# Routed experts with slots on partitions in the first layer, a scatter of 512 tokens in one product, and a sum held turned

## The chip, the cores and the metric

The kernel runs on one core of a Trainium2 chip. The metric is the device time of one execution in microseconds (us). Engines are named as in the profile: PE (TensorE), DVE (VectorE), ACT (ScalarE), POOL (GpSimd) and SP (the queue that issues most DMAs).

## The reference

A decoder of two layers over 2 x 256 tokens of 128 features: self-attention, cross-attention and an expert layer in each, each followed by a layer norm. The change is in the last expert layer (64 experts, 6 of them for each token, hidden size 88), to which a shared expert of hidden size 176 is added:

```python
scores = jax.nn.softmax(xf @ gate_w.T, axis=-1)
_, idx = jax.lax.top_k(scores + gate_b, K)
...
xb = jnp.zeros((E, CAP, D), xf.dtype).at[se, pos].set(xf[tok], mode='drop')
h = jax.nn.silu(jnp.einsum('ecd,eid->eci', xb, w1)) * jnp.einsum('ecd,eid->eci', xb, w3)
yb = jnp.einsum('eci,edi->ecd', h, w2)
...
y = jnp.zeros_like(xf).at[tok].add(contrib * wf[:, None])
z = jax.nn.silu(xf @ ws1.T) * (xf @ ws3.T) @ ws2.T
return (y + z).reshape(shape)
```

with E = 64 experts, K = 6, CAP = 64 slots per expert, D = 128, T = 512 tokens. Then x = layernorm(x + that).

## The kernel before

All arithmetic of the routed experts but the gathering is in float32. Each engine runs its own program; the order within an engine is the order written in its block, and semaphores tie the engines together.

The last expert layer works in three parts. First the router picks experts and gives each chosen (token, expert) a slot. Then eight products per eight slots gather the tokens: XBT[feature, expert, slot] (L1101). Then comes the loop over 32 pairs of experts, `pair(t, r)`, written once for PE, ACT and DVE and called by `run_pairs`: the first four and the last rounds written out, the others in a hardware loop (`Fori`) of four rounds a turn.

Round t works on three pairs at once:

- DVE makes PW (L1830, `weights`), 128 tokens x 4 tiles x 128 slots of two experts: the one-hot PH of token and slot times the token's weight, for pair t + 1.
- PE turns it by four transposes (L1116) into a bank of PSUM, and ACT copies it into PM, a ring of four (L1396): slots on partitions, 512 tokens in a row. This is for pair t.
- PE does the first layer of pair t (L1122): four products, each with a weight matrix w1 or w3 of one expert (128 x 88) as the stationary operand and the expert's 64 slots as moving columns. The result has the hidden units on 88 partitions. ACT takes Silu of the w1 half (GG, L1400), DVE multiplies by the w3 half (HG, L1844).
- PE does the second layer of pair t - 1 (L1132): for each expert 64 columns of HG stationary, w2 with 128 columns moving, the two experts on the two column halves of the array. ACT copies the result to YS (L1406): slots on partitions, features in a row.
- PE scatters pair t - 2 (L1138): for each of four token tiles, 128 columns of PM stationary and YS moving, added up in one bank, O_BANK, tokens on partitions.

A float32 product shows in the trace as two instructions, a transpose as one. O_BANK begins with the shared expert's second layer (L1091: eight products over four token tiles and two halves of the hidden units) and holds the whole sum at the end; DVE then adds X (L1850) and the last norm follows. Expert weights come through a ring of four places (w13r, w2r), which SP refills once the second layer of the pair that used the place is done (L461, L463).

`turned` and `turned_out` count turns of 128 x 128 tiles on PE and their copies on ACT; before the loop both stand at 14. `half(R, b)` is the part of R of sequence b. Y_BANK is bank 7, which the loop before doesn't use.

Of the kernel before, what the change touches and what calls it, by code (L numbers as in the profile page):

```python
# [14 lines left out]
P = 128  # L15
B, T, S2 = 2, 256, 512
N = B * T
NT = N // P
# [58 lines left out]
def decoder(nc, x, ctx, mask_x0, mask_x1, consts, halfs, cols, rows, gate_rows, lora, w_a0, w_x0, wq_t_x0, wo_x0, null_kv,  # L77
            gate0, w_e0, w_a1, w_x1, w_out, gate1, w13_e1, w2_e1, ws13, ws2, out):
    with ExitStack() as stack:
# [152 lines left out]
        GG = sb("GG", [F1, 2, 2 * CAP])  # L232
        HG = sb("HG", [F1, 2, 2 * CAP])
# [133 lines left out]
        def run_pairs(eng, pair, ahead=0):  # L367

            for t in range(RING):
                pair(t, t)  # L370
            with eng.Fori(1, PAIRS // RING - ahead) as i:
                for r in range(RING):
                    pair(RING * i + r, r)
            for t in range(PAIRS - RING * ahead, PAIRS + 2):
                pair(t, t % RING)

        def known(t):
            return isinstance(t, int)
# [13 lines left out]
        class e1:  # L392
# [17 lines left out]
            hidden = sem("e1_hidden")  # L410
            silu = sem("e1_silu")
# [155 lines left out]
        def _(pe):  # L567
# [521 lines left out]
            for t in range(NT):  # L1089
                for k in range(2):  # L1090
                    nc.tensor.matmul(ps[:, O_BANK, t * P:(t + 1) * P], ZH[:, k, t * P:(t + 1) * P], ws2_sb[:, k, :],  # L1091
                                     start=(t == 0 and k == 0), stop=False, skip_group_check=True)
# [14 lines left out]
            def pair(t, r):  # L1107


                p = r % 2  # L1110
                if not known(t) or t < PAIRS:
                    pe.wait_ge(e1.pw, t + 1)
                    if not known(t) or t >= 2:
                        pe.wait_ge(e1.pm, t - 1)
# [3 lines left out]
                    if not known(t) or t >= 2:  # L1118
                        pe.wait_ge(e1.hg, t - 1)
                    pe.wait_ge(ring_full[r], X0_FULL + (((t - r) * (32 // RING) + 32) if not known(t) else 32 * (t // RING + 1)))  # L1120
                    for k in range(4):
                        last = nc.tensor.matmul(ps[0:F1, 2 + p, k * CAP:(k + 1) * CAP], w13r[:, r, 2 * (k % 2) + k // 2, :],  # L1122
                                                XBT[:, ds(2 * t + k % 2, 1), :].rearrange("p e s -> p (e s)"),
                                                start=True, stop=True)
                    last.then_inc(e1.hidden, 1)
                if not known(t) or 1 <= t < PAIRS + 1:
                    q, rr = 1 - p, (r - 1) % RING
                    pe.wait_ge(e1.hg, t)
                    if not known(t) or t >= 3:
                        pe.wait_ge(e1.ys, t - 2)  # L1130
                    for k in range(2):
                        last = nc.tensor.matmul(ps[k * CAP:(k + 1) * CAP, 4 + q, 0:P], HG[:, q, k * CAP:(k + 1) * CAP],  # L1132
                                                w2r[:, rr, k, :], start=True, stop=True)
                    last.then_inc(e1.y, 1)
                if not known(t) or t >= 2:
                    pe.wait_ge(e1.ys, t - 1)
                    for k in range(NT):
                        last = nc.tensor.matmul(ps[:, O_BANK, k * P:(k + 1) * P], PM[:, (r - 2) % RING, k * P:(k + 1) * P], YS[:, p, :],  # L1138
                                                start=False, stop=False, skip_group_check=True)
                    last.then_inc(e1.added, 1)  # L1140

            run_pairs(pe, pair)


        @block.scalar
        def _(act):
# [243 lines left out]
            def pair(t, r):  # L1390
                p = r % 2
                if not known(t) or t < PAIRS:
                    act.wait_ge(e1.pw_t, t + 1)
                    if not known(t) or t >= 4:
                        act.wait_ge(e1.added, t - 3)
                    nc.scalar.copy(PM[:, r, :], ps[:, p, :]).then_inc(e1.pm, 1)  # L1396
                    act.wait_ge(e1.hidden, t + 1)
                    if not known(t) or t >= 2:
                        act.wait_ge(e1.hg, t - 1)
# [517 lines left out]
```

## Time and profile before

| | us |
|---|---|
| median of 3 runs | 489.15 |
| the runs | 486.34, 489.15, 489.35 |
| the profiled execution | 485.93 |
| its span, first to last instruction | 484.1 |
| of it, the loop over pairs, first transpose to the add of X | 396.83 to 477.34 |

The span is what the trace shows; the profiled execution's time is 1.8 us longer, for what lies around it. Both stand at the lower end of the runs. Mean granted clock of TensorE over the span: 0.969 of full speed.

### The profile page before, as it was taken

The numbers are of one execution on the slowest core, as the hardware profiler recorded it, in microseconds if no ns is written. First come the engines' busy times: TensorE is split into PE (matmuls) and PEld (weight loads), VectorE is DVE, ScalarE is ACT, GpSimd is POOL, SyncE is SP. The second block draws the span as 40 slices with busy tenths as digits, with TensorE's granted clock in tenths as the row PEclk, the third lists the DMA queues.
The fourth block names the chain that finished last, engine by engine and source line by source line (L and its number), as shares of the span: only waits on it lengthen the run. The fifth ranks groups of instructions, "written<-read, shape, count | busy, mean of one in ns | idle before, by whom it ended". The sixth has DMA issues, their size and how long they took to land.

```text
span 484.1 us, 10149 instructions
## 1 busy us (share of the span) xinstructions
PE 436.9 (90%) x3526; PEld 312.6 (65%) x3526; DVE 264.9 (55%) x885; ACT 264.4 (55%) x673; POOL 128.6 (27%) x170
## 2 busy tenths in 40 slices
PE   5999988799899997998999799999986899999994
PEld 4666654466565564656888667765653448999993
DVE  1566627644655536555576646385644935555542
ACT  2469764574665726546134567678862264444441
POOL 4000015688788657780030100100000000000000
PEclk9889999799999999999999899999997999999999
DMA  8910000001001030000000000000000003333320
GB/s 263 361 74 2 2 16 18 16 19 33 18 18 32 18 107 1 1 0 1 2 0 1 2 1 3 2 1 2 1 1 1 1 1 114 111 105 102 106 89 22
DMA packets 15228, 20.23 MB, mean 42 GB/s; under 512 B 2163, under 2 KB 14027, under 8 KB 14931
## 3 DMA queue, kind: packets, MB, share of 16 engines
q1 hardware_dynamic: 14147, 19.18, 12.1%
q10 hardware_dynamic: 1040, 0.52, 0.4%
q8 instruction: 24, 0.39, 0.3%
q14 instruction: 17, 0.14, 0.1%
HBM read 19.43 MB, written 0.26 MB: 41 GB/s over the span
## 4 chain that ended last, share of the span: by engine, by line
PE 74%; DVE 13%; ACT 6%; issue 5%; DMA 1%; POOL 1%; POOLq 0%; SPq 0%; DVEq 0%; ACTq 0%
PE ps L1138 7%; PE ps L615 6%; PE ps L752 6%; PE ps L778 6%; PE ps L603 5%; PE ps L638 5%; PE ps L766 4%; PE ps L1122 4%; PE ps L740 4%; DVE region L1562 3%; PE ps L1116 3%; PE ps L1101 3%; PE ps L917 3%; PE ps L1132 2%; PE ps L906 2%
## 5 line engine op out<-in xcount | busy, mean ns | idle before, releaser
L527 POOL TENSOR_SCALAR region<-region,XI 128x512 f32<-128x512 f32 x60 | 93.2, 1565 | 28.1 <-DVE XI L1572 28.1
L493 POOL TENSOR_TENSOR rstd<-ve,mhalf 128x2 f32<-128x2 f32 (+1 forms) x17 | 13.0, 764 | 305.9 <-DVE ve L1426 305.9
L1562 DVE CUSTOM_DVE_ANT_0 region<-ps,negpad,SN 128x512 f32<-128x512 f32 x64 | 45.4, 748 | 32.5 <-PE ps L752 32.5
L1162 ACT ACTIVATE region<-region,NM 128x128 f32<-128x128 f32 (+1 forms) x128 | 47.7, 450 | 7.1 <-DVE NM L1461 4.1
L1172 ACT COPY region<-ps 128x384 f32<-128x384 f32 (+1 forms) x96 | 38.2, 449 | 19.5 <-PE ps L615 19.3
L766 PE MATMUL ps<-cs,region 128*128 128x128 f32 x256 | 34.6, 279 | 14.6 <-DVE region L1584 14.2
L766 PEld LDWEIGHTS ps<-cs,region 128*128 128x128 f32 x256 | 29.3, 144 | 28.5 <-issue 24.7
L1237 ACT ACTIVATE region<-region,XM 128x513 f32<-128x513 f32 x64 | 45.7, 719 | 2.4 <-DVE XM L1562 2.4
L615 PE MATMUL ps<-cs,region 128*128 128x128 f32 x256 | 40.6, 294 | 0.3 <-ACT region L1172 0.2
L1396 ACT COPY e0w<-ps 128x512 f32<-128x512 f32 x32 | 18.7, 585 | 37.8 <-PE ps L1116 37.8
L615 PEld LDWEIGHTS ps<-cs,region 128*128 128x128 f32 x256 | 28.7, 146 | 13.8 <-issue 8.6
L1138 PE MATMUL ps<-YS,e0w 128*128 128x128 f32 x256 | 36.8, 288 | 0.0
L1830 DVE TENSOR_TENSOR PW<-region,negpad 128x512 f32 (+1 forms) x32 | 33.5, 1050 | 1.8 <-issue 1.8
L1138 PEld LDWEIGHTS ps<-YS,e0w 128*128 128x128 f32 x256 | 30.9, 191 | 5.3 <-issue 5.3
L752 PE MATMUL ps<-region 64*128 64x512 f32 x128 | 32.5, 626 | 0.0
L1844 DVE TENSOR_TENSOR HG<-GG,ps 88x128 f32<-88x128 f32 x32 | 9.1, 283 | 42.0 <-PE ps L1132 22.6
L603 PE MATMUL ps<-region,QT 32*128 32x128 f32 (+1 forms) x256 | 31.4, 367 | 0.6 <-ACT QT L1208 0.6
L778 PE MATMUL ps<-region 128*64 128x256 f32 x256 | 31.2, 386 | 0.0
L1453 DVE CUSTOM_DVE_ANT_0 region<-ps,cs 128x128 f32<-128x128 f32 x64 | 19.1, 354 | 14.9 <-PE ps L603 14.7
L1453 DVE CUSTOM_DVE_ANT_0 region<-ps,negrel 128x128 f32<-128x128 f32 x64 | 19.1, 354 | 12.7 <-PE ps L603 12.5
L1584 DVE COPY region<-ps 128x512 f32<-128x512 f32 x32 | 22.0, 686 | 5.6 <-PE ps L766 5.5
L638 PE MATMUL ps<-region,VM 128*36 128x64 f32 (+2 forms) x384 | 25.0, 267 | 0.0
(231 smaller groups left out, 795.5 us busy)
## 6 DMA issues: line engine op xcount, KB each, us to landing
w13r<-in_w_e SPq DMA_DIRECT2D x32, 176.0 KB
x0ring<-in_w_x SPq DMA_DIRECT2D x16, 192.0 KB
w2r<-in_w_e SPq DMA_DIRECT2D x32, 88.0 KB
e0w<-in_w_e SPq DMA_DIRECT2D x1, 2048.0 KB
hs<-in_halfs SPq DMA_DIRECT2D x1, 1024.0 KB
C<-in_ctx ACTq DMA_DIRECT2D x1, 512.0 KB, 4.1
region<-in_wq_t_x SPq DMA_DIRECT2D x1, 512.0 KB, 5.2
wo_all<-in_wo_x SPq DMA_DIRECT2D x1, 512.0 KB, 6.1
```

The source lines that it names most:

```text
L527: last = nc.gpsimd.tensor_scalar(SR[:, v % HR, q, 0:S2], SR[:, v % HR, q, 0:S2], XI[:, v % HR, q:q + 1], None, ALU.mult)
L603: last = nc.tensor.matmul(ps[:, bank + k, q * P:q * P + (q + 1) * P], QT[rows, b * T + q * P:b * T + (q + 1) * P], keys[rows, r, b * T:b * ...
L615: last = nc.tensor.transpose(ps[:, PT_BANK + k, j * P:(j + 1) * P], SRA[:, g % RING_A, k, j * P:(j + 1) * P], ident)
L638: last = nc.tensor.matmul(ps[64 * k:64 * k + VW, O_BANK, pair * T + span.start:pair * T + span.stop], v[:, 2 * pair + k, :], PTA[:, g % RI ...
L752: nc.tensor.matmul(ps[:, S_BANK + 2 * k + q, :], QC[rows, u % 2, q * P:(q + 1) * P], KC[rows, u % 2, :], start=True, stop=True).then_inc(x ...
L766: last = nc.tensor.transpose(ps[:, T_BANK + half, (kt % 2) * T + q * P:(kt % 2) * T + (q + 1) * P], SR[:, v % HR, q, kt * P:(kt + 1) * P], ...
L778: last = nc.tensor.matmul(ps[XD * k:XD * k + XD, XO_BANK, (u % 2) * T:(u % 2 + 1) * T], VC[:, u % 3, kt, k * XD:(k + 1) * XD], TR[(2 * u + ...
L1138: last = nc.tensor.matmul(ps[:, O_BANK, k * P:(k + 1) * P], PM[:, (r - 2) % RING, k * P:(k + 1) * P], YS[:, p, :], start=False, stop=False ...
L1162: last = nc.scalar.activation(probs, ps[:, 2 * (g % 2) + k, cols] if stage == A1 else probs, ACT.Exp, bias=NM[:, g % RING_A, 2 * k + q:2 * ...
L1172: nc.scalar.copy(PTA[:, g % RING_A, k, 0:w], ps[:, PT_BANK + k, 0:w]).then_inc(att.flip_act, 1)
L1237: last = nc.scalar.activation(SR[:, v % HR, q, :], SR[:, v % HR, q, :], ACT.Exp, bias=XM[:, v % HR, q:q + 1], scale=-1.0, accum_out=XS[:, ...
L1562: last = nc.vector.tensor_tensor_reduce(out=SR[:, v % HR, q, 0:S2], in0=ps[:, 2 * k + q, :], in1=negpad[:, b, :], scale=1.0, scalar=SN[:, ...
```

## The change

Four edits in the last expert layer:

- *First layer.* The slots become the stationary operand (XBT of one expert, 128 x 64), and w1 and w3 of that expert side by side the moving one (176 columns): two products instead of four, the two experts on the two column halves. The result has slots on partitions, so GG and HG become 128 x 88. The second layer needs the hidden units on partitions, so HG is turned back: one transpose on PE into Y_BANK and one copy on ACT into HT.
- *Scatter.* YS becomes the stationary operand and PM with all 512 tokens the moving one: one product instead of four. O_BANK now holds the sum with features on partitions. The shared expert's second layer is swapped alike: two products instead of eight.
- *End.* The sum is copied to OT on ACT, half by half, turned by two transposes each on PE, and added to X on DVE, half by half.
- *Order.* On PE, a round is now: transposes of PW (pair t), turn of HG (t - 1), first layer (t), scatter (t - 2), second layer (t - 1). On ACT: PM, HT, Silu, YS. `run_pairs` has no hardware loop any more; all 34 rounds are written out on PE, ACT and DVE (SP keeps its loop).

```diff
--- before.py
+++ after.py
@@ -229,8 +229,9 @@
         ZG = part_of(e0f[0:F1, :], 0, k=2, n=N)
         ZH = part_of(e0f[0:F1, :], 1024, k=2, n=N)
         PM = part_of(e0f, 2048, i=RING, n=N)
-        GG = sb("GG", [F1, 2, 2 * CAP])
-        HG = sb("HG", [F1, 2, 2 * CAP])
+        GG = sb("GG", [P, 2, F1])
+        HG = sb("HG", [P, 2, F1])
+        HT = sb("HT", [F1, 2, P])
         PW = sb("PW", [P, 2, NT, 2 * CAP])
         YS = sb("YS", [P, 2, P])
 
@@ -364,18 +365,9 @@
         A0_STEPS = tuple(range(16)) + 3 * (None,)
         L1_STEPS = tuple(range(16, 32)) + 2 * (None,) + tuple(range(32, 48)) + 3 * (None,)
 
-        def run_pairs(eng, pair, ahead=0):
-
-            for t in range(RING):
-                pair(t, t)
-            with eng.Fori(1, PAIRS // RING - ahead) as i:
-                for r in range(RING):
-                    pair(RING * i + r, r)
-            for t in range(PAIRS - RING * ahead, PAIRS + 2):
+        def run_pairs(pair):
+            for t in range(PAIRS + 2):
                 pair(t, t % RING)
-
-        def known(t):
-            return isinstance(t, int)
 
         class x1m:
             flag = sem("x1m_flag")
@@ -408,6 +400,8 @@
             pw_t = sem("e1_pw_t")
             pm = sem("e1_pm")
             hidden = sem("e1_hidden")
+            hidden_t = sem("e1_hidden_t")
+            hidden_out = sem("e1_hidden_out")
             silu = sem("e1_silu")
             hg = sem("e1_hg")
             y = sem("e1_y")
@@ -1086,10 +1080,9 @@
                                             start=(j == 0), stop=(j == t))
             last.then_inc(e1.count_ps, 1)
             pe.wait_ge(e1.z_mult, 1)
-            for t in range(NT):
-                for k in range(2):
-                    nc.tensor.matmul(ps[:, O_BANK, t * P:(t + 1) * P], ZH[:, k, t * P:(t + 1) * P], ws2_sb[:, k, :],
-                                     start=(t == 0 and k == 0), stop=False, skip_group_check=True)
+            for k in range(2):
+                nc.tensor.matmul(ps[:, O_BANK, :], ws2_sb[:, k, :], ZH[:, k, :], start=(k == 0), stop=False,
+                                 skip_group_check=True)
             pe.wait_ge(e1.parts, 2)
             for g in range(8):
                 for t in range(NT):
@@ -1105,41 +1098,45 @@
             pe.wait_ge(e1.gather_act, 8)
 
             def pair(t, r):
-
-
-                p = r % 2
-                if not known(t) or t < PAIRS:
+                p, q, rr = r % 2, 1 - r % 2, (r - 1) % RING
+                if t < PAIRS:
                     pe.wait_ge(e1.pw, t + 1)
-                    if not known(t) or t >= 2:
+                    if t >= 2:
                         pe.wait_ge(e1.pm, t - 1)
                     for k in range(NT):
                         last = nc.tensor.transpose(ps[:, p, k * P:(k + 1) * P], PW[:, p, k, :], ident)
                     last.then_inc(e1.pw_t, 1)
-                    if not known(t) or t >= 2:
-                        pe.wait_ge(e1.hg, t - 1)
-                    pe.wait_ge(ring_full[r], X0_FULL + (((t - r) * (32 // RING) + 32) if not known(t) else 32 * (t // RING + 1)))
-                    for k in range(4):
-                        last = nc.tensor.matmul(ps[0:F1, 2 + p, k * CAP:(k + 1) * CAP], w13r[:, r, 2 * (k % 2) + k // 2, :],
-                                                XBT[:, ds(2 * t + k % 2, 1), :].rearrange("p e s -> p (e s)"),
+                if 1 <= t < PAIRS + 1:
+                    pe.wait_ge(e1.hg, t)
+                    nc.tensor.transpose(ps[0:F1, Y_BANK, 0:P], HG[:, q, :], ident).then_inc(e1.hidden_t, 1)
+                if t < PAIRS:
+                    pe.wait_ge(ring_full[r], X0_FULL + 32 * (t // RING + 1))
+                    for k in range(2):
+                        last = nc.tensor.matmul(ps[k * CAP:(k + 1) * CAP, 2 + p, 0:2 * F1],
+                                                XBT[:, ds(2 * t + k, 1), :].rearrange("p e s -> p (e s)"),
+                                                w13r[:, r, 2 * k:2 * k + 2, :].rearrange("p k f -> p (k f)"),
                                                 start=True, stop=True)
                     last.then_inc(e1.hidden, 1)
-                if not known(t) or 1 <= t < PAIRS + 1:
-                    q, rr = 1 - p, (r - 1) % RING
-                    pe.wait_ge(e1.hg, t)
-                    if not known(t) or t >= 3:
+                if t >= 2:
+                    pe.wait_ge(e1.ys, t - 1)
+                    nc.tensor.matmul(ps[:, O_BANK, :], YS[:, p, :], PM[:, (r - 2) % RING, :], start=False, stop=False,
+                                     skip_group_check=True).then_inc(e1.added, 1)
+                if 1 <= t < PAIRS + 1:
+                    pe.wait_ge(e1.hidden_out, t)
+                    if t >= 3:
                         pe.wait_ge(e1.ys, t - 2)
                     for k in range(2):
-                        last = nc.tensor.matmul(ps[k * CAP:(k + 1) * CAP, 4 + q, 0:P], HG[:, q, k * CAP:(k + 1) * CAP],
+                        last = nc.tensor.matmul(ps[k * CAP:(k + 1) * CAP, 4 + q, 0:P], HT[:, q, k * CAP:(k + 1) * CAP],
                                                 w2r[:, rr, k, :], start=True, stop=True)
                     last.then_inc(e1.y, 1)
-                if not known(t) or t >= 2:
-                    pe.wait_ge(e1.ys, t - 1)
-                    for k in range(NT):
-                        last = nc.tensor.matmul(ps[:, O_BANK, k * P:(k + 1) * P], PM[:, (r - 2) % RING, k * P:(k + 1) * P], YS[:, p, :],
-                                                start=False, stop=False, skip_group_check=True)
-                    last.then_inc(e1.added, 1)
-
-            run_pairs(pe, pair)
+
+            run_pairs(pair)
+            for b in range(B):
+                pe.wait_ge(turned_out, 15 + b)
+                for i in range(2):
+                    t = 2 * b + i
+                    last = nc.tensor.transpose(ps[:, 4 if b else Y_BANK, i * P:(i + 1) * P], OT[:, t * P:(t + 1) * P], ident)
+                last.then_inc(turned, 1)
 
 
         @block.scalar
@@ -1388,24 +1385,32 @@
                                ps[:, g % 4, :].rearrange("p (s e) -> p s e", s=8)).then_inc(e1.gather_act, 1)
 
             def pair(t, r):
-                p = r % 2
-                if not known(t) or t < PAIRS:
+                p, q = r % 2, 1 - r % 2
+                if t < PAIRS:
                     act.wait_ge(e1.pw_t, t + 1)
-                    if not known(t) or t >= 4:
+                    if t >= 4:
                         act.wait_ge(e1.added, t - 3)
                     nc.scalar.copy(PM[:, r, :], ps[:, p, :]).then_inc(e1.pm, 1)
+                if 1 <= t < PAIRS + 1:
+                    act.wait_ge(e1.hidden_t, t)
+                    if t >= 3:
+                        act.wait_ge(e1.y, t - 2)
+                    nc.scalar.copy(HT[:, q, :], ps[0:F1, Y_BANK, 0:P]).then_inc(e1.hidden_out, 1)
+                if t < PAIRS:
                     act.wait_ge(e1.hidden, t + 1)
-                    if not known(t) or t >= 2:
+                    if t >= 2:
                         act.wait_ge(e1.hg, t - 1)
-                    nc.scalar.activation(GG[:, p, :], ps[0:F1, 2 + p, 0:2 * CAP], ACT.Silu).then_inc(e1.silu, 1)
-                if not known(t) or 1 <= t < PAIRS + 1:
-                    q = 1 - p
+                    nc.scalar.activation(GG[:, p, :], ps[:, 2 + p, 0:F1], ACT.Silu).then_inc(e1.silu, 1)
+                if 1 <= t < PAIRS + 1:
                     act.wait_ge(e1.y, t)
-                    if not known(t) or t >= 3:
+                    if t >= 3:
                         act.wait_ge(e1.added, t - 2)
                     nc.scalar.copy(YS[:, q, :], ps[:, 4 + q, 0:P]).then_inc(e1.ys, 1)
 
-            run_pairs(act, pair)
+            run_pairs(pair)
+            act.wait_ge(e1.added, PAIRS)
+            for b in range(B):
+                nc.scalar.copy(OT[:, b * T:(b + 1) * T], ps[:, O_BANK, b * T:(b + 1) * T]).then_inc(turned_out, 1)
 
 
         @block.vector
@@ -1825,7 +1830,7 @@
                                         ALU.is_equal).then_inc(e1.onehot, 1)
             def weights(t, p):
 
-                if not known(t) or t >= 2:
+                if t >= 2:
                     dve.wait_ge(e1.pw_t, t - 1)
                 nc.vector.tensor_tensor(PW[:, p].rearrange("p t (e s) -> p t e s", e=2),
                                         PH[:, :, :, ds(2 * t, 2)].rearrange("p t s e -> p t e s"),
@@ -1834,22 +1839,23 @@
 
             def pair(t, r):
                 p = r % 2
-                if not known(t) or t < PAIRS - 1:
+                if t < PAIRS - 1:
                     weights(t + 1, 1 - p)
-                if not known(t) or t < PAIRS:
+                if t < PAIRS:
                     dve.wait_ge(e1.hidden, t + 1)
                     dve.wait_ge(e1.silu, t + 1)
-                    if not known(t) or t >= 2:
-                        dve.wait_ge(e1.y, t - 1)
-                    nc.vector.tensor_tensor(HG[:, p, :], GG[:, p, :], ps[0:F1, 2 + p, 2 * CAP:4 * CAP],
+                    if t >= 2:
+                        dve.wait_ge(e1.hidden_t, t - 1)
+                    nc.vector.tensor_tensor(HG[:, p, :], GG[:, p, :], ps[:, 2 + p, F1:2 * F1],
                                             ALU.mult).then_inc(e1.hg, 1)
             dve.wait_ge(e1.onehot, 8)
             weights(0, 0)
-            run_pairs(dve, pair, ahead=1)
-            dve.wait_ge(e1.added, PAIRS)
-            nc.vector.tensor_tensor(R[:], ps[:, O_BANK, :].rearrange("p (t d) -> p t d", t=NT), X[:],
-                                    ALU.add).then_inc(e1.router, 1)
-            dve.wait_ge(e1.router, 1)
+            run_pairs(pair)
+            for b in range(B):
+                dve.wait_ge(turned, 15 + b)
+                nc.vector.tensor_tensor(half(R, b), ps[:, 4 if b else Y_BANK, 0:T].rearrange("p (t d) -> p t d", t=2),
+                                        half(X, b), ALU.add).then_inc(e1.router, 1)
+            dve.wait_ge(e1.router, 2)
             norm(nm.LAST, R, X, EPS_POST)
 
 
```

## Rows read from the trace of the kernel before

**Rows 1.** The page, section 1: busy us of each engine, share of the span, instructions.

```profile
PE 436.9 (90%) x3526; PEld 312.6 (65%) x3526; DVE 264.9 (55%) x885; ACT 264.4 (55%) x673; POOL 128.6 (27%) x170
```

**Rows 2.** Table by stretches (us: busy, instructions), 20 us within the loop over pairs.

```profile
425.00:445.00 20.00, 20.00 (x194) 18.09 (x193) 10.51 (x17) 8.98 (x24) 0.00 (x0) 1.00 0.34 108
```

**Rows 3.** The list of waits in 400 to 460 us: total us, times, longest.

```profile
PEld ps L1138 <- issue: 4.1, 24, 0.2
...
PE ps L1116 <- DVE PW L1830: 0.3, 1, 0.3
```

**Rows 4.** Timeline of one round: start us, us, what, [idle before <-releaser].

```profile
427.32 0.60 PE L1116 MATMUL ps<-cs,PW 128*128 128x128 f32 x4
...
427.76 0.77 PE L1122 MATMUL ps<-region,w13r 128*88 x8
427.96 0.58 ACT L1396 COPY e0w<-ps 128x512 f32<-128x512 f32 x1 [1.18 <-PE ps L1116]
...
428.45 0.44 PE L1132 MATMUL ps<-w2r,HG 88*64 88x128 f32 x4
428.56 0.27 ACT L1400 ACTIVATE GG<-ps 88x128 f32<-88x128 f32 x1
...
428.82 1.16 PE L1138 MATMUL ps<-YS,e0w 128*128 128x128 f32 x8
428.92 0.28 DVE L1844 TENSOR_TENSOR HG<-GG,ps 88x128 f32<-88x128 f32 x1 [1.02 <-PE ps L1132]
428.94 0.27 ACT L1406 COPY YS<-ps 128x128 f32<-128x128 f32 x1
...
429.82 0.27 PE L1116 MATMUL ps<-cs,PW 128*128 128x128 f32 x1
```

**Rows 5.** Timeline of PE at the step from L1132 to L1138, two narrow windows.

```profile
428.62 0.28 PE L1132 MATMUL ps<-w2r,HG 88*64 88x128 f32 x2
...
428.82 0.49 PE L1138 MATMUL ps<-YS,e0w 128*128 128x128 f32 x2
```

**Rows 6.** Timeline of PE in the cross-attention of layer 0, three narrow windows.

```profile
113.48 1.02 PE L734 MATMUL ps<-CNT,x0ring 128*128 128x512 f32 x2
...
113.91 0.59 PE L734 MATMUL ps<-CNT,x0ring 128*128 128x512 f32 x1
...
119.89 0.60 PE L752 MATMUL ps<-region 64*128 64x512 f32 x2
120.41 0.70 PE L728 MATMUL ps<-XT,x0ring 128*128 128x256 f32 x2
```

**Rows 7.** Timeline of the first two pairs.

```profile
398.50 0.28 DVE L1844 TENSOR_TENSOR HG<-GG,ps 88x128 f32<-88x128 f32 x1 [7.60 <-ACT GG L1400]
...
398.71 1.01 DVE L1830 TENSOR_TENSOR PW<-region,negpad 128x512 f32<-128x512 f16 x1
...
399.78 0.66 PE L1116 MATMUL ps<-cs,PW 128*128 128x128 f32 x4 [0.27 <-DVE PW L1830]
```

**Rows 8.** Timeline of the end of the loop.

```profile
472.29 0.60 PE L1116 MATMUL ps<-cs,PW 128*128 128x128 f32 x4
...
475.25 2.05 PE L1138 MATMUL ps<-YS,e0w 128*128 128x128 f32 x16
...
477.34 0.69 DVE L1850 TENSOR_TENSOR R<-ps,X 128x512 f32<-128x512 f32 x1 [3.16 <-PE ps L1138]
```

**Rows 9.** Timeline of a turn of two tiles at the end of the attention of layer 1.

```profile
365.85 0.42 DVE L1494 TENSOR_TENSOR R<-ps,XB 128x256 f32<-128x256 f32 x1 [1.25 <-PE ps L675]
...
368.65 0.50 PE L573 MATMUL ps<-cs,X 128*128 128x128 f32 x2 [2.83 <-DVE X L1431]
369.18 0.37 ACT L1213 COPY XT<-ps 128x256 f32<-128x256 f32 x1 [7.71 <-PE ps L573]
```

**Rows 10.** Timeline of PE at the shared expert's second layer.

```profile
379.86 2.05 PE L1091 MATMUL ps<-ws_sb,e0w 88*128 88x128 f32 x16 [1.71 <-DVE e0w L1818]
381.75 0.38 PE L1101 MATMUL ps<-region,XH 128*128 128x512 f16 x1
```

## The prediction

> **What bounds the kernel now.** I went from the page's busy shares to the stage, then to one round of it. The page has PE busy for 90% of the span [rows 1]. The change touches only the last stage, the loop over 32 pairs of experts, so its table by stretches decides: between 425 and 445 us PE is busy in 20.00 of 20.00 us at a granted clock of 1.00 (the upper level, 2.4 GHz), DVE in 10.51 and ACT in 8.98, with the DMA engines at 0.34 [rows 2]. The list of waits says the same: over 60 us of the loop PE waits 0.3 us for another engine, once [rows 3]. So a round costs what its PE instructions cost in their order, and the reader should now look at one round instruction by instruction.
>
> I call PE's steps of a round T (the four transposes of PW, L1116), F (first layer, L1122), S (second layer, L1132) and A (scatter, L1138). By their first starts they take 0.44 (427.32 to 427.76), 0.69 (to 428.45), 0.37 (to 428.82) and 1.00 us (to 429.82): 2.50 in all [rows 4]. From T of pair 2 at 399.78 to T of pair 31 at 472.29 are 29 rounds in 72.51 us, again 2.50 each [rows 7, 8].
>
> Inside a round there are two kinds of cost. **Streaming:** A of two pairs takes 2.05 us for 16 instructions and A of one pair 1.16 for 8 [rows 4, 8], so eight more cost 0.89, 0.111 each for 128 columns; T has 0.109 each (0.60 less the last one's 0.27, over 3). A product with 512 moving columns starts its second instruction 0.43 us after its first (113.48, 113.91) [rows 6]. So time goes with the columns that stream, about 0.107 per 128. **Changing the shape:** S uses the array in column halves, 88*64, and its four instructions start in couples: the first couple at 428.45, the second at 428.62, so two of 0.107 run at the same time. But from that second couple to A's first start are 0.20 us, 0.09 more than its columns take, and A's second instruction starts 0.49 - 0.28 = 0.21 after its first, 0.10 more than all later ones [rows 5]; the list of waits shows the same place as "issue" before A's weight load, 24 times 0.17 [rows 3]. Entering S costs the like: 0.09, and 0.06 between its couples (0.17 against 0.107). L752, in row halves, to L728, whole, shows it again: 120.41 - 119.89 = 0.52 where 0.43 of columns streamed [rows 6]. So each change of shape costs PE 0.09, plus the first weight load that nothing hides: 0.10 for a full product, 0.06 for a half, and 0.06 for a transpose (T after an idle stretch takes 0.66, T in the middle 0.60) [rows 4, 7].
>
> **The change, part by part.** *First layer.* Four products with 64 moving columns become two with 176 on column halves. They need 0.147 per couple (176/128 of 0.107) if the halves overlap as in S: entry 0.09, load 0.06, two couples 0.29, exit 0.09, so 0.53 in place of 0.69, a gain of 0.16. If the halves didn't overlap it would be 0.29 more.
>
> *New turn of HG (H).* One transpose of 128 x 88 on PE: 0.11 by T's rate. It stands between T and F and so waits for HG of the pair before. Behind that wait PE has F, A and S queued, and ACT's Silu and DVE's HG wait for F. The slack, counted from the end of a T: H and the entry put F at 0.2, and H for this pair's HG comes one round later, at 2.56. In between ACT does the PM copy (0.58), the new HT copy (bounds 0.27 as L1400 and 0.58 as L1396; I take 0.27, the nearest size), Silu (0.27), and DVE does HG (0.28) [rows 4, 7]. PM starts 0.16 after T's last columns, as in the round shown, so HT is out at 1.0, Silu ends at 1.3, and HG, which followed Silu's end by 0.1 to 0.2, at 1.7: 0.8 us to spare before H at 2.56. S needs HT at 1.7 (0.11 + 0.53 + 0.96 + 0.09), 0.7 after it is out. I price both new waits at nothing, and 3 us for each 0.1 by which a round should overrun, over 29 rounds.
>
> *Scatter.* Eight instructions of 128 columns become two of 512: 0.86 against 0.89. The Trainium skill, "TensorEngine Tiling (Array Packing)", section Instruction Overhead, says that each matmul has some 60 cycles of overhead; by that, six fewer would save an estimated 0.15 us a round, 4.4 in 29. The rows above speak against it: 0.111 per 128 columns and 0.43 per 512 leave 0.03 for all eight, so it gets no chance of its own below.
>
> *Shape changes.* The order becomes T H | F | A | S |, with the array whole, halved, whole, halved: four changes a round instead of two. S now stands last, and T follows it. F's two are counted above but for the exposed load of A (0.10), which A paid behind S before as well; new are S's entry behind A (in the 0.69 of F before, 0.09) and T's exposed load (0.06).
>
> *Sum of a round:* T 0.44 + 0.06 = 0.50; H 0.11; F 0.53; A 0.10 + 0.86 = 0.96; S with entry and exit 0.09 + 0.37 = 0.46. Together 2.56 to 2.57 against 2.50, so 0.07 more, and 29 rounds give **+2.0**. ACT would have 0.58 + 3 x 0.27 = 1.4 and DVE 1.3 of it, so neither becomes the bound.
>
> *Loop unrolled.* Of the 29 rounds from pair 2 to 31 some were written out before and some looped, and their mean of 2.50 is that of the looped round shown; the waits show no branch on PE either: nothing. *Refill:* the queue on SP waits for S, which comes about 1 us later in the round; w13r is then asked for two rounds, T and H ahead of F's need, 5.8 us, with DMA at 0.34: nothing, and 3 us per 0.1 if that cover is gone.
>
> *Shared expert.* 16 instructions (379.86 to 381.75, 1.89) [rows 10] become four of 512 columns: 0.10 + 4 x 0.43 = 1.82. **-0.1.**
>
> *Start of the loop.* H of pair 0 waits for HG (398.50 + 0.28, so 398.84); then F (without A behind it, and so without a change of shape to S) and S follow, some 1.0 with the HT copy in between, and T of pair 2 can start at 399.85 instead of 399.78, when PW is ready too (398.71 + 1.01, then DVE's HG no longer stands before it) [rows 7]: **+0.1.**
>
> *End of the loop.* Before, from T of pair 31 (472.29) to the end of A (477.30): 5.01 [rows 8]. After: a round of 2.57; A of pair 30 can't start before YS of pair 30, whose copy starts 0.32 after S's last start and lasts 0.27 [rows 4, 5], at 3.00; A takes 1.05 to S of pair 31 (4.06); YS follows (4.55 to 4.81); the last A starts at 4.86 and ends at 5.99 (0.10 + 0.43 + its last 0.59). **+1.0.** Then the sum must be turned back: copy of 128x256 on ACT 0.37, two transposes 0.50, add on DVE 0.42 [rows 9], the second half one copy behind the first, so that its add ends 0.04 + 0.37 + 0.37 + 0.05 + 0.50 + 0.04 + 0.42 = 1.8 to 1.9 after A; the old add ended 0.04 + 0.69 after it [rows 8]. **+1.1.**
>
> Sum: +2.0 - 0.1 + 0.1 + 1.0 + 1.1 = **+4.1 us**. Against the profiled execution that is 485.93 + 4.1 = 490.0. The runs shown spread over 486.34 to 489.35, and the profiled one is at their lower end; on their median, 489.15, it is **493.3**.
>
> **The rivals.** *A, faster: the two added changes of shape cost nothing.* Then a round saves another 0.30 (0.09 + 0.06 at F's entry, 0.09 + 0.06 behind S) and is 2.26: -0.24 x 29 = -7.0, with +2.1 outside the rounds -4.9: 484.3. Against it stand the two changes that the round has now and pays. The skill's page named above, section Performance Considerations, recommends just this swap of the operands with column tiling for up to twice the speed when at most 64 columns stream; its section Key Properties says that changing the mode drains the engine. The trace agrees with the second, at 0.20 per change for S to A.
>
> *B, slower: the halves of F don't overlap.* 0.29 more a round, +8.5: 502. The couples of S start together, which speaks against it; F streams 176 columns where S streams 128.
>
> *C, slower: H waits.* It decides once F, PM copy, HT copy, Silu and HG together take over 0.8 us more than their rows. 0.2 over it would be +6: 499. ACT's share of 1.4 in 2.57 speaks against it.
>
> *D, the change does not do what it says:* PE stands at the unrolled code or at late weights. Nothing in the rows shows it; 0.1 a round is +3: 496.
>
> **How the numbers follow.** Forecast 0.70, A 0.10, B 0.07, C 0.09, D 0.04. About 1% (4.9 us) is what a measurement can tell from no change, and the forecast is close to it: of its 0.70 I give 0.42 to within, 0.25 to slower and 0.03 to faster; A is split 0.05 and 0.05; B, C and D are slower. So faster 0.08, within 0.47, slower 0.45. The forecast's own range is 489 to 496 (0.02 on each of two prices per round is 1.2 us, the end of the loop 1 us, and the runs before differ by 3). For 8 in 10 it goes from 487 to C's 499.5.
>
> **What would show it.** Right: PE without waits in the rounds, 2.56 to 2.57 from T to T; F's instructions in couples, 0.19 to 0.21 between them; A's two starts 0.53 apart; 0.2 between S's second couple and T; H starting at once behind T; from the last A to the statistics 1.9 us. Wrong: F's four instructions 0.147 apart one by one (B); idle time before H released by HG, or before S by HT (C); "issue" in the middle of a step, or waits on ring_full (D); a round under 2.4 (A).

## The result, and the profile after

The changed kernel takes 491.65 us (median of 20 runs) against 488.05 us before (20 runs); the ratio of the means is 1.0092 with a 95% interval of 1.0067 to 1.0116, so some 4.5 us slower (the medians differ by 3.6). Forecast were 4.1. All ratios to the kernel before leave out runs over 1.5% above the fastest of their kernel, which leaves three runs of one kernel below. A second measurement, beside one of the experiments, gave 1.0107 (1.0047 to 1.0166).

The two traces must not be compared by their spans. They differ by 490.1 - 484.1 = 6.0 us, but 2.0 of that had gone by before the first instruction that the change touches: the shared expert's second layer starts at 379.86 us before [rows 10] and at 381.90 after:

```profile
381.90 1.98 PE L1084 MATMUL ps<-e0w,ws_sb 88*128 88x512 f32 x4 [1.71 <-DVE e0w L1823]
```

From that start to the end of the span (called the stage below) it is 104.2 us before and 108.2 after, **+4.0**. All kernels below are compared by this stage, and by their ratios.

First the table by stretches of the changed kernel, the line that answers to [rows 2], and the list of waits of 402 to 462 us:

```profile
425.00:445.00 20.00, 20.00 (x116) 9.30 (x115) 8.91 (x17) 9.22 (x32) 0.00 (x0) 1.00 0.37 107
```
```profile
PEld ps L1129 <- ACT HT L1398: 17.4, 23, 0.8
```

PE is still busy for all of the 20 us at the upper clock, and the other engines for less than half of it: the bound has not moved. The waits need care: the 17.4 us "PEld ps L1129 <- ACT HT" are idle time of the weight loads, not of PE, and they don't lengthen the round. They are the time between A's last weight load and S's, while A's columns stream; HT is only the last semaphore that came in that time. The timeline of one round shows it (start us, us, what, [idle before <-releaser]):

```profile
430.00 0.66 PE L1107 MATMUL ps<-cs,PW 128*128 128x128 f32 x4
...
430.49 0.27 PE L1111 MATMUL ps<-cs,HG 128*88 128x128 f32 x1
430.69 0.59 ACT L1393 COPY e0w<-ps 128x512 f32<-128x512 f32 x1 [0.31 <-PE ps L1107]
...
430.69 0.52 PE L1115 MATMUL ps<-w13r,region 128*64 128x176 f32 x4
...
431.14 1.12 PE L1122 MATMUL ps<-e0w,YS 128*128 128x512 f32 x2
431.17 0.26 ACT L1398 COPY HT<-ps 88x128 f32<-88x128 f32 x1
431.33 0.25 ACT L1403 ACTIVATE GG<-ps 128x88 f32<-128x88 f32 x1
431.67 0.24 DVE L1849 TENSOR_TENSOR HG<-GG,ps 128x88 f32<-128x88 f32 x1 [1.38 <-PE ps L1115]
...
432.20 0.44 PE L1129 MATMUL ps<-w2r,HT 88*64 88x128 f32 x4
...
432.57 0.66 PE L1107 MATMUL ps<-cs,PW 128*128 128x128 f32 x4
```

Compare with [rows 4]. T starts at 430.00 and again at 432.57: a round of 2.57 instead of 2.50, as worked out (2.56 to 2.57). T has 0.66 instead of 0.60, H starts 0.11 after T's last instruction, F's second couple starts 0.20 after its first (430.89 and 430.69), A's two instructions take 1.12, and between A's first start (431.14) and S's (432.20) lie 1.06. HT is ready at 431.17 + 0.26 = 431.43, 0.77 before S; HG at 431.67 + 0.24 = 431.91, 1.15 before H at 433.06, the start of H in the next round. Neither new wait holds PE.

The start of the loop, to be read against [rows 7]:

```profile
398.80 0.66 PE L1107 MATMUL ps<-cs,PW 128*128 128x128 f32 x4 [1.10 <-ACT region L1384]
...
400.33 0.24 DVE L1849 TENSOR_TENSOR HG<-GG,ps 128x88 f32<-128x88 f32 x1 [7.39 <-ACT GG L1403]
...
400.63 0.31 PE L1111 MATMUL ps<-cs,HG 128*88 128x128 f32 x1
...
401.70 0.66 PE L1107 MATMUL ps<-cs,PW 128*128 128x128 f32 x4
```

From T of pair 0 (398.80) to T of pair 2 (401.70) it is 2.90 us, against 2.95 before.

The end of the loop, to be read against [rows 8]:

```profile
476.31 0.66 PE L1107 MATMUL ps<-cs,PW 128*128 128x128 f32 x4
...
479.32 1.13 PE L1122 MATMUL ps<-e0w,YS 128*128 128x512 f32 x2
...
480.38 0.44 PE L1129 MATMUL ps<-w2r,HT 88*64 88x128 f32 x4
480.86 0.27 ACT L1408 COPY YS<-ps 128x128 f32<-128x128 f32 x1 [1.37 <-PE ps L1129]
...
481.18 1.12 PE L1122 MATMUL ps<-e0w,YS 128*128 128x512 f32 x2 [0.36 <-ACT YS L1408]
482.35 0.65 ACT L1413 COPY OT<-ps 128x256 f32<-128x256 f32 x2 [1.22 <-PE ps L1122]
...
482.77 0.71 PE L1138 MATMUL ps<-cs,OT 128*128 128x128 f32 x4 [0.46 <-ACT OT L1413]
483.25 0.76 DVE L1856 TENSOR_TENSOR R<-ps,X 128x256 f32<-128x256 f32 x2 [5.01 <-PE ps L1138]
484.04 0.87 DVE L1424 BATCH_NORM_STATS2 st<-R 128x6 f32<-128x128 f32 x4
```

From T of pair 31 (476.31) to the end of A (481.18 + 1.12 = 482.30) are 5.99 us, as forecast, against 5.01. PE waits 0.36 for YS here, where before the scatter of pair 30 covered the copy of pair 31. From there to the statistics it is 484.04 - 482.30 = 1.74, against 0.77: the two copies, turns and adds.

### The profile page after: what moved, and what is told of

It reads as the page before. It is cut to its first block, busy times and chain, and to the rows that moved or that the text cites. A ratio compares the mean times of both kernels' runs of the same rounds, so it can differ in the third digit from the quotient of the medians.

```text
span 490.1 us, 9377 instructions
## 1 busy us (share of the span) xinstructions
PE 441.7 (90%) x3230; PEld 278.8 (57%) x3230; DVE 261.7 (53%) x886; ACT 266.4 (54%) x707; POOL 128.8 (26%) x170
## 4 chain that ended last, share of the span: by engine, by line
PE 73%; DVE 12%; ACT 6%; issue 5%; POOL 3%; DMA 1%; POOLq 0%; SPq 0%; DVEq 0%; ACTq 0%
PE ps L1122 7%; PE ps L609 6%; PE ps L746 6%; PE ps L772 5%; PE ps L597 5%; PE ps L632 5%; PE ps L760 4%; PE ps L1107 4%; PE ps L734 3%; DVE region L1567 3%; PE ps L1115 3%; PE ps L1094 3%; PE ps L911 3%; PE ps L1129 2%; PE ps L900 2%
## 5 line engine op out<-in xcount | busy, mean ns | idle before, releaser
L1122 PE MATMUL ps<-e0w,YS 128*128 128x512 f32 x64 | 36.0, 645 | 0.5 <-ACT YS L1408 0.4
L1849 DVE TENSOR_TENSOR HG<-GG,ps 128x88 f32<-128x88 f32 x32 | 7.9, 246 | 49.1 <-PE ps L1115 39.1
L1835 DVE TENSOR_TENSOR PW<-region,negpad 128x512 f32<-128x512 f16 x32 | 32.8, 1027 | 0.0
L1408 ACT COPY YS<-ps 128x128 f32<-128x128 f32 x32 | 8.5, 266 | 34.6 <-PE ps L1129 34.4
```

Of the source, the lines that this page charges most:

```text
L1122: nc.tensor.matmul(ps[:, O_BANK, :], YS[:, p, :], PM[:, (r - 2) % RING, :], start=False, stop=False, skip_group_check=True).then_inc(e1.ad ...
```

## The experiments

The first three each take one part of the change alone; the others change the order of the steps or add work to a round. The table at the end of this section has all numbers together.

### All rounds written out, nothing else

```diff
-            for t in range(RING):
-                pair(t, t)
-            with eng.Fori(1, PAIRS // RING - ahead) as i:
-                for r in range(RING):
-                    pair(RING * i + r, r)
-            for t in range(PAIRS - RING * ahead, PAIRS + 2):
+            for t in range(PAIRS + 2):
                 pair(t, t % RING)
```

> The kernel before with all 34 rounds written out on PE, ACT and DVE and nothing else changed. By the theory of the prediction (PE's instructions set the round, the loop's branch is hidden) a round stays at 2.50 us and the time within 1 us of before, ratio 1.000. By the rival that writing the rounds out is itself what cost the time, it would show most of the 4.5 us: ratio 1.008 to 1.010, with idle time of PE inside the rounds.

The ratio is 1.0009 (0.9974 to 1.0044), the round 2.50 and the stage 104.3 us, as before within 0.1. Neither the loop's branch nor writing the rounds out costs PE anything that shows.

### First layer alone

The changed kernel with these parts taken back:

```diff
-                    nc.tensor.matmul(ps[:, O_BANK, :], YS[:, p, :], PM[:, (r - 2) % RING, :], start=False, stop=False,
-                                     skip_group_check=True).then_inc(e1.added, 1)
+                    for k in range(NT):
+                        last = nc.tensor.matmul(ps[:, O_BANK, k * P:(k + 1) * P], PM[:, (r - 2) % RING, k * P:(k + 1) * P], YS[:, p, :],
+                                                start=False, stop=False, skip_group_check=True)
+                    last.then_inc(e1.added, 1)
```

and likewise the shared expert's products, and the one add of X at the end in place of copy, turn and two adds.

> The changed kernel with the scatter and the shared expert's second layer put back on token tiles (four products, tokens on partitions) and the old add at the end; first layer, turn of HG and order stay. Theory: T 0.50, H 0.11, F 0.53, A 0.10 + 0.89, S 0.46, a round of 2.59 to 2.60, so 0.03 more than the changed kernel's 2.57; from T of pair 31 to the end of A 6.0 to 6.1; no turn at the end. Against before +0.095 x 29 + 1.1 + 0.1 = +4.0 us, ratio 1.008. Rival, the turn back at the end is the larger half of the loss: ratio 1.004 or less, with a round at 2.53 or less.

The ratio is 1.0053 (1.0020 to 1.0087). The round is 2.60 and from T of pair 31 to the end of A pass 6.09 us, both as expected; the interval of the ratio reaches up to the 1.008 expected, and the stage is 108.3, the same within 0.1 as with the whole change. So the first layer with its turn and the new order carries the whole loss: 29 x 0.10 in the rounds and 1.1 at the end of the loop. The rival falls: the turn at the end is not there, and the stage is no shorter.

### Scatter alone

The kernel before, with its order and its hardware loop, and:

```diff
-                    for k in range(NT):
-                        last = nc.tensor.matmul(ps[:, O_BANK, k * P:(k + 1) * P], PM[:, (r - 2) % RING, k * P:(k + 1) * P], YS[:, p, :],
-                                                start=False, stop=False, skip_group_check=True)
-                    last.then_inc(e1.added, 1)
+                    nc.tensor.matmul(ps[:, O_BANK, :], YS[:, p, :], PM[:, (r - 2) % RING, :], start=False, stop=False,
+                                     skip_group_check=True).then_inc(e1.added, 1)
```

with the shared expert's second layer swapped, and the copies, turns and adds at the end.

> The kernel before with only the swapped scatter, the swapped second layer of the shared expert and the turn at the end; first layer, order and hardware loop as before. Theory: T 0.44, F 0.69, S 0.37, A 0.10 + 0.86, a round of 2.46 to 2.47 (0.03 less than before); at the end +1.0 for the turn back and -0.1; shared expert -0.1; together -0.2 us, ratio 1.000. Rival, each matmul has a fixed cost of its own, so six fewer a round save 0.15: a round of 2.35 and ratio 0.992.

Timeline of PE over one round:

```profile
430.33 0.60 PE L1115 MATMUL ps<-cs,PW 128*128 128x128 f32 x4
...
431.83 1.13 PE L1136 MATMUL ps<-e0w,YS 128*128 128x512 f32 x2
432.80 0.60 PE L1115 MATMUL ps<-cs,PW 128*128 128x128 f32 x4
```

T follows T by 2.47 (430.33 to 432.80), 0.03 less than before. The ratio is 0.9994 (0.9959 to 1.0029), the stage 104.2: what the rounds give, 29 x 0.03, the turn at the end takes. Six instructions fewer a round save 0.03 and not 0.15, the difference that the prediction read from the rows (0.89 against 0.86). It goes against a reading of the overhead per matmul in the Trainium skill ("TensorEngine Tiling (Array Packing)", section Instruction Overhead) as a cost that every product adds; the page's own example, that one moving column takes as long as 60, can also be read as a floor for short products.

### Two changes of shape instead of four

The forecast says that the changes of shape eat what the couples of F win. If that is so, the same instructions in another order must be faster than both kernels: H and T together, then F and S, both halved, then A. In the diffs of this section and the next, a line in parentheses stands for the code of that step.

```diff
             def pair(t, r):
                 p, q, rr = r % 2, 1 - r % 2, (r - 1) % RING
+                if 1 <= t < PAIRS + 1:
+                    (turn of HG, pair t - 1)
                 if t < PAIRS:
                     (transposes of PW, pair t)
-                if 1 <= t < PAIRS + 1:
-                    (turn of HG, pair t - 1)
                 if t < PAIRS:
                     (first layer, pair t)
-                if t >= 2:
-                    (scatter, pair t - 2)
+                if t == PAIRS:
+                    (scatter, pair t - 2)
                 if 1 <= t < PAIRS + 1:
                     (second layer, pair t - 1)
+                if t >= 2 and t != PAIRS:
+                    (scatter, pair t - 2)
```

On ACT the copy to HT moves ahead of the copy to PM.

> The changed kernel with PE's round in the order H T F S A, so that the array is whole for H, T and A and halved for F and S: two changes of shape a round instead of four, same instructions. On ACT the copy HT stands before PM; after the last F the scatter of pair 30 comes before S of pair 31. Theory, each change has its price: a round loses 0.30 and is 2.27; from T of pair 31 to the end of A 5.2 to 5.3; against the changed kernel -9.4 us, against before -5 us, ratio 0.989 to 0.990. Rival, the loss comes from the added work and the added waits (H, its copy, the longer chain from F to H) and not from the changes of shape: the round stays at 2.57 or grows, as the chain F, Silu, HG, H now has 0.3 us to spare instead of 0.8; ratio 1.008 or more.

The ratio is 0.9847 (0.9773 to 0.9921), from three runs only. The round is 2.27 (mean of the 29 rounds 2.272), from T of pair 31 to the end of A are 5.16 us, just under what was expected, and the stage takes 99.6: 8.6 less than with the change, 4.6 less than before. These 4.6 us would be a ratio of 0.991; the stage is the firmer of the two. The first rounds cost 1.0 more than thought, since H now stands ahead of T there and PE waits for HG:

```profile
397.01 0.31 PE L1110 MATMUL ps<-cs,HG 128*88 128x128 f32 x1 [0.72 <-DVE HG L1855]
...
398.94 0.31 PE L1110 MATMUL ps<-cs,HG 128*88 128x128 f32 x1 [0.50 <-DVE HG L1855]
```

The idle time in front of H (L1110) is released by HG, 0.72 and 0.50 us.

### The same order, T first in rounds 1 and 2

```diff
-                if 1 <= t < PAIRS + 1:
+                if 3 <= t < PAIRS + 1:
                     (turn of HG, pair t - 1)
                 if t < PAIRS:
                     (transposes of PW, pair t)
+                if 1 <= t < 3:
+                    (turn of HG, pair t - 1)
```

and the same for the copies HT and PM on ACT.

> The order H T F S A again, but in rounds 1 and 2 T stands before H (and PM before HT on ACT), so that PE does the transposes of PW while HG of the pair before is made. Theory: a round stays at 2.27; from T of pair 0 to T of pair 2 takes 2.9 us, as in the changed kernel, instead of the 3.9 of the order H first, where PE waited 0.7 and 0.5 us for HG; so 1.0 us less than that kernel, 9.5 less than the changed one and 5.6 less than before: ratio 0.988 to 0.989. Rival, the wait only moves to H of round 3: no gain over the order H first.

Timeline of one later round, then of the start of the loop:

```profile
426.28 0.27 PE L1110 MATMUL ps<-cs,HG 128*88 128x128 f32 x1
...
426.39 0.60 PE L1119 MATMUL ps<-cs,PW 128*128 128x128 f32 x4
...
426.92 0.52 PE L1126 MATMUL ps<-w13r,region 128*64 128x176 f32 x4
...
427.27 0.39 PE L1138 MATMUL ps<-w2r,HT 88*64 88x128 f32 x4
...
427.59 1.13 PE L1103 MATMUL ps<-e0w,YS 128*128 128x512 f32 x2
...
427.85 0.24 DVE L1865 TENSOR_TENSOR HG<-GG,ps 128x88 f32<-128x88 f32 x1 [1.07 <-PE ps L1126]
...
428.55 0.27 PE L1110 MATMUL ps<-cs,HG 128*88 128x128 f32 x1
```
```profile
395.57 0.66 PE L1119 MATMUL ps<-cs,PW 128*128 128x128 f32 x4 [1.10 <-ACT region L1395]
...
398.47 0.66 PE L1119 MATMUL ps<-cs,PW 128*128 128x128 f32 x4
...
399.17 0.52 PE L1126 MATMUL ps<-w13r,region 128*64 128x176 f32 x4
...
399.64 0.26 ACT L1404 COPY HT<-ps 88x128 f32<-88x128 f32 x1
...
399.96 0.44 PE L1138 MATMUL ps<-w2r,HT 88*64 88x128 f32 x4 [0.28 <-ACT HT L1404]
...
401.29 0.27 PE L1110 MATMUL ps<-cs,HG 128*88 128x128 f32 x1
...
401.40 0.60 PE L1119 MATMUL ps<-cs,PW 128*128 128x128 f32 x4
```

In the later round H, T, F, S and A follow each other without a gap; F and S start 0.35 apart, with no change between them, and H returns after 2.27. HG (427.85 + 0.24 = 428.09) is out 0.46 before H at 428.55. At the start T of pair 2 now comes 2.9 us after T of pair 0, as expected, but the next round takes 401.40 - 398.47 = 2.93. S of pair 1 waits for HT, which stands behind PM on ACT in that round: S starts 0.79 after F (399.17 to 399.96) instead of 0.35. The round also holds two turns, since H of pair 2 (401.29) already stands ahead of T of pair 3; that is another 0.11. So 0.66 of the 1.0 came back, most of it in another wait than the rival named, and the stage is 99.3, 0.3 better. The ratio of this measurement is 0.9970 (0.9931 to 1.0008), which the stage alone would not have given; so it was measured again, with the changed kernel beside it:

> The changed kernel once more, beside the next one on the same chip, since the time up to the shared expert's second layer, which no kernel here changes, differed by up to 6 us between executions and blurs the whole times. Theory: from that product's first start to the end 108.2 us as before; ratio to the kernel before 1.008 to 1.010.

> The order H T F S A with T first in rounds 1 and 2, once more. Theory: from the shared expert's second layer to the end 99.2 us, 5.0 less than before and 8.9 less than the changed kernel: ratio to the kernel before 0.990, to the changed kernel 0.982. Rival, the half-clock stretches come more often or fall into the loop with this order and eat the gain: ratio to before 0.995 or more, and a stretch of half clock between 400 and 465 us where the profile catches one.

The changed kernel is at 1.0107 (1.0047 to 1.0166), its stage at 108.2; the new order at 0.9894 (0.9859 to 0.9930), its stage at 99.3 again. Medians are 492.95 and 483.07, a ratio of 0.980. The granted clock from 400 to 465 us is 1.00 in both traces, so that rival falls. The first, weaker ratio is not explained by anything in the stage; below is what is seen of the spread.

### The order with the old scatter

The order with H first in every round ("Two changes of shape instead of four"), with scatter, shared expert and last add as in the kernel before.

> The order H T F S A with the scatter and the shared expert's second layer on token tiles and the old add at the end. Theory: A costs 0.03 more a round (2.30), the turn at the end falls away (-1.0), the shared expert takes 0.07 more: together within 0.3 us of the order H first with the swapped scatter, ratio to before 0.990. Rival, the swapped scatter is what makes the short round possible: 2.4 or more.

The ratio is 0.9903 (0.9862 to 0.9944), the round 2.30, the stage 99.8 against 99.6. The scatter's swap is worth nothing in this order either, 0.03 a round against one turn at the end.

### The price of a change of shape by itself

Two more products of S's size, whose result is overwritten, once where the array is halved anyway and once where it is whole.

```diff
                 if 1 <= t < PAIRS + 1:
                     pe.wait_ge(e1.hidden_out, t)
                     if t >= 3:
                         pe.wait_ge(e1.ys, t - 2)
+                    if 3 <= t < PAIRS:
+                        for k in range(2):
+                            nc.tensor.matmul(ps[k * CAP:(k + 1) * CAP, 4 + q, 0:P], HT[:, p, k * CAP:(k + 1) * CAP],
+                                             cs[0:F1, 0:P], start=True, stop=True)
```

> The changed kernel with two more products per round, of the size and shape of the second layer (64 columns of HT of an older pair stationary, 128 columns moving), whose result is overwritten; they stand right before S, where the array is halved anyway. Theory: only their columns cost, two couples of 0.107: a round of 2.57 + 0.21 = 2.79.

The same products between T and H, with a wait for YS ahead of them (each of the two kernels was run once):

> The same two extra products, but between T and H, where the array is whole before and after: two more changes of shape a round. Theory: columns 0.21, entry 0.09, first load 0.05, exit 0.09, first load of H 0.06: a round of 2.57 + 0.51 = 3.08, 0.29 more than with the products beside S. Rival, no price for the change itself: 2.79 as beside S.

The chains of waits over a round, first beside S, then apart (start us, us, what). A piece of the chain runs from the end of the step before to the end of its own:

```profile
430.78 0.37 PE ps L1130 x4
431.15 0.22 PE ps L1133 x4
431.37 0.59 PE ps L1107 x4
...
434.16 0.59 PE ps L1107 x4
```
```profile
430.27 0.59 PE ps L1107 x4
430.85 0.37 PE ps L1112 x4
431.22 0.24 PE ps L1116
...
433.34 0.59 PE ps L1107 x4
```

Beside S the extra products (L1130) and S (L1133) together take 0.37 + 0.22, that is 0.22 more than S alone, and the round is 434.16 - 431.37 = 2.79. Apart (L1112), they take 0.37, and H (L1116) behind them 0.24 instead of 0.11, since PE leaves the halves there and H's weight load is exposed; the round is 433.34 - 430.27 = 3.07. The same work costs 0.22 or 0.50 us by its place: two changes of shape cost 0.28 a round. Expected were 0.29.

### All together

The round is the mean from T of pair 2 to T of pair 31 (for the last three kernels, one round in mid-loop); the stage is the span less the first start of the shared expert's second layer.

| kernel | round | T of pair 31 to end of A | stage | ratio to before |
|---|---|---|---|---|
| before | 2.50 | 5.01 | 104.2 | |
| changed | 2.57 | 5.99 | 108.2 | 1.0092, 1.0107 |
| rounds written out | 2.50 | 5.01 | 104.3 | 1.0009 |
| first layer alone | 2.60 | 6.09 | 108.3 | 1.0053 |
| scatter alone | 2.47 | 4.91 | 104.2 | 0.9994 |
| two changes of shape | 2.27 | 5.16 | 99.6 | 0.9847 |
| the same, old scatter | 2.30 | 5.25 | 99.8 | 0.9903 |
| the same, T first early | 2.27 | 5.16 | 99.3 | 0.9970, 0.9894 |
| second layer twice | 2.79 | | | |
| second layer apart | 3.07 | | | |

## Why the prediction was right

The time moved by 4.5 us where 4.1 were forecast, and for the reason given; 4.1 lies inside the measured interval (3.3 to 5.7). The range of the forecast, 489 to 496, is wider than the effect; what tests the mechanism is the stage. By the terms of the sum, measured in the stage:

- *Rounds:* 2.573 - 2.500 = 0.073 each, 29 of them +2.1 (forecast +2.0). F is two couples, and the two added changes of shape outweigh what they win; the two orders and the doubled second layer show that this is the cause, by removing two changes (-0.30 a round) and by adding two (+0.28).
- *H and its waits:* H costs 0.11, its two waits nothing, with 1.15 and 0.77 us to spare where 0.8 and 0.7 were worked out.
- *Scatter:* 0.03 a round, shown alone and in the new order.
- *Shared expert:* T of pair 0 comes 16.90 us after its start instead of 16.97: -0.07 (forecast -0.1).
- *Start of the loop:* T of pair 0 to T of pair 2 takes 2.90 instead of 2.95: -0.05 (forecast +0.1, the one term with the wrong sign). T of pair 2 had waited for PW [rows 7]; now it follows S without a wait, as worked out. But the working took over the old times of HG of pair 0: HG now starts 1.53 us after the loop's first T instead of 1.67 and takes 0.24 instead of 0.28, so H starts 1.83 after that T where 2.01 was worked out. From H to T of pair 2 it then took 1.07 instead of 1.0.
- *End of the loop:* +0.98 (forecast +1.0); *turn at the end:* 1.74 - 0.77 = +0.97 (forecast +1.1).

Together +3.9 (the stage shows 4.0) against +4.1. That the sums agree within 0.2 owes something to misses of either sign: +0.1 in the rounds, -0.15 at the start, -0.1 at the turn. Rival A, free changes of shape, and rival B, halves that don't overlap, both fall with the round of 2.57; C needed 0.8 us that the chain has not lost; D falls with the rounds written out alone, and the list of waits after shows none for weights.

One reading of the prediction was too wide: "time goes with the columns that stream" doesn't hold for F in the kernel before (the old F). Its last four instructions of 64 columns start 0.077 us apart (428.05 to 428.28), where 0.107 per 128 gives 0.053. Its weight loads take as long as its products:

```profile
427.65 0.74 PEld L1122 LDWEIGHTS ps<-region,w13r 128*88 128x88 f32 x8
```

So 0.17 us of the old F was not streaming (0.69 less 0.43 for the columns and 0.09 for S's entry), about as much as the whole gain of 0.16 in F. The sum didn't suffer, as it started from the measured 0.69. The weight loads seem to set that pace: the 16 products of L713 in the same trace (shown in the last section), each with 128 columns of weights and only two moving ones, start 0.113 apart (1.95 us less the last one's 0.25, over 15). By that rate 88 columns of weights take an estimated 0.078. The old A, at 0.111 with 128 columns of weights and 128 moving, stands at the same pace. No run here tries it on F.

That the Trainium skill's page on tiling ("TensorEngine Tiling (Array Packing)", section Key Properties) warns of a drain at each change of mode agrees with all of this; the runs here put a price on it: 0.14 to 0.15 us for each change, weight load included.

## What to carry to other kernels

When a round is bound by TensorE, read it start by start: the columns that stream (for the short products of the old F more likely their weight loads) are one cost, the places where the array changes its shape another, and both stand in the profile of the kernel before. An operand swap that halves a step can lose all of it if it puts the halved step between whole ones; put the halved steps next to each other first (here -0.30 us a round, more than the swap itself gave), and check that the shorter round still leaves the longest chain between engines some room (0.46 us for HG here).

## What was not expected

The code ahead of the stage, the same in all kernels, took from 378.3 to 385.1 us in their traces. Part of the difference comes from stretches at a granted clock of 0.50 (1.2 GHz). Here are the granted clocks of two pages, in 40 slices, of the first layer alone and of the scatter alone:

```profile
PEclk9789999799999999999999669999995999999998
```
```profile
PEclk9999999799999999999999889999997999999999
```

The first starts the stage at 385.11 us, with dips in four places ahead of it, two of them deeper (66 and 5); the second at 383.28 with dips in three. At the dip 66 the first has a granted clock of 0.50 from 276 to 290 us, the kernel before, in the same code, only from 274 to 280. But the kernel before also has dips in four places and started the stage at 379.86, earlier than the second with its three. The row of the page does not show everything: near the start PE can be slow where it stands at 9. Here are the same 16 products in the kernel before and in the scatter alone:

```profile
18.12 1.95 PE L713 MATMUL ps<-nk,region 128*128 128x2 f32 x16
```
```profile
18.75 3.58 PE L713 MATMUL ps<-nk,region 128*128 128x2 f32 x16
```

For both stretches the trace gives a granted clock of 1.00, but the second takes 1.8 times as long. The eight products behind them (L603) take 0.92 and 1.65 us, and 1.65 is also what eight such products take in the kernel before at a granted clock of 0.50, from 22.18 us on. By 28.53 and 31.80 us, where both run them in 0.92 again, 3.3 of the 3.4 us between the two starts are there. So in these two traces nearly all of the difference is time in which PE ran slow at the start, and this time changes from execution to execution; what sets it was not tried.

The ratios here have intervals of 0.5 to 1.5% from end to end, as wide as most of the effects, and this spread ahead of the stage is the likely reason. The stage itself was the same within 0.1 us where a kernel was traced twice (108.2 and 99.3), which is why it was measured by itself.
